# Writing out the batch loops of three engines, and a fourth bank for the up products: a transformer block with a mixture of experts on one core

## The chip, the cores and the metric

The kernel runs on one core of a Trainium2 chip. The metric is device time in microseconds for one launch. Five engines work side by side, each with its own instruction stream: TensorE (PE; its weight loads are PEld), VectorE (DVE), ScalarE (ACT), GpSimd (POOL) and SyncE (SP), which here only issues transfers. They meet through semaphores.

## What is computed

The input x is 8 batches of 1024 tokens of 128 channels in fp32. Layer 1 is attention with 16 heads of 8 channels, then a residual sum and a norm. Layer 2 is a mixture of 8 experts, of which each token takes 2, beside a shared expert, then again a residual sum and a norm:

```python
attn = softmax(einsum('bhnd,bhmd->bhnm', q * HD ** -0.5, k))
x = layernorm(x + (attn @ v) @ w_proj + b_proj)
shared = (silu(x @ sw1) * (x @ sw3)) @ sw2
s = sigmoid(x @ router_w.T)
comb = gates of the 2 experts with the largest s + router_bias
routed = sum_e comb[:, e] * (gelu(x @ ew1[e]) @ ew2[e])
x = layernorm(x + shared + routed)
```

## The kernel before

The kernel has three blocks that matter, each with one program per engine, and a barrier between blocks: the q, k and v products; attention; and the tail, which holds the experts. In the second and third block a program is a `body` that handles one batch. `rounds` (L36) writes the first and the last batch out and puts the six between into a hardware loop; `unrolled` (L46) writes all of them out:

```python
def rounds(eng, n, body):
    body(0, True, n == 1)
    if n > 2:
        with eng.Fori(1, n - 1) as it:
            body(it, False, False)
    if n > 1:
        body(n - 1, False, True)
```

In the loop the batch number is a register. Every semaphore value that depends on it (`count`, L24) is then calculated by the engine's own register instructions ahead of the wait. All five engines use `rounds` in both blocks.

**Attention.** For a pair of heads and 128 keys, TensorE makes the scores of 512 queries (`score_pair`, L774), ScalarE turns them into exponentials, 128x1024 at a time (L864), and TensorE multiplies these with the values (`weigh`, L790). Three pairs are in flight. A batch has 128 of ScalarE's exponentials. Between them run the "fronts" of the batch before, in four steps: transposes of the attention output (`turn_attn`, L508), projection (`project`, L515), transposes of the normed sum (`turn_x1`, L524) and router (`router`, L531). VectorE drains each of them; the router's logits go through a small Exp on ScalarE (L858), once per 512 tokens.

**The tail.** A chunk is 512 tokens, so there are 16, two per batch (`u`). Each has twelve up products, called rises here (`rise`, L1019: three products of 512 columns each into one PSUM bank), and nine down products, called falls (`fall`: fall 0 is the shared expert, L1045; falls 1 to 8 the experts, L1042). Rises 0 to 3 feed the shared expert: ScalarE takes the sigmoid of rises 0 and 2 (L1087), VectorE makes silu from it (L1142) and then gated, with rises 1 and 3 (L1148). Rises 4 to 11 go through Gelu on ScalarE (L1095) into `act_h`, a ring of three buffers. Each fall is added to `acc` on VectorE (L1116 for fall 0, L1119 for the others). The order on TensorE is written by hand: fall n stands behind rise n + 5, falls 7 and 8 behind rises 0 and 1 of the next chunk. Rises turn in the banks 2, 3 and 4 (`H_BANKS`), falls in 5, 6 and 7. A rise waits until the bank's last reader is done (`up_free`, three rises back). VectorE's order in a chunk is: add of fall 7, silu 0, gated 0, add 8, silu 1, gated 1, adds 0 to 6 with the statistics of the chunk before after add 2. GpSimd splits off the low part of the input (`xl`) and makes the final norm. The fronts of the last batch run within the first two chunks, in banks 0 (both transposes) and 1 (projection, router).

Of the kernel before, what the change touches and what calls it, by code (L numbers as in the profile page):

```python
# [12 lines left out]
P = 128  # L13
# [60 lines left out]
def seq_postln_moe_kernel(nc: bass.Bass, xT, x, w_qkv, w_proj, b_proj, router_wT, router_bias,  # L74
# [31 lines left out]
    with ExitStack() as top:  # L106
# [534 lines left out]
        with ExitStack() as ctx:  # L641
# [111 lines left out]
            def _(pe):  # L753
# [72 lines left out]
                def body(b, first, last):  # L826
# [16 lines left out]
                    if last:  # L843
                        turn(it, OCH - 1)
                rounds(pe, B, body)

            @block.scalar
            def _(act):
                def body(b, first, last):
                    for h in range(2):  # L850
                        it = b * 2 + h
                        for p in range(PAIRS):
                            s, pair = divmod(p, 2)
                            w, off = divmod(h * STEPS + s, NT)
                            if not first and w % STAGES == STAGES - 1 and off == NT - 1 and pair == 0:
                                n, c, stage, bank = front_of(b, w)
                                act.wait_ge(logits, n + 1)
                                act.activation(sg[:], psum[:, bank, 0:CT * E].rearrange("p (t e) -> p t e", e=E),  # L858
                                               ACT.Exp, scale=-1.0).then_inc(sig_out, 1)
                            act.wait_ge(scores, count(it, PAIRS, p + 1))  # L860
                            if pair == 0:

                                wait(act, pv, count(it, STEPS, s - EXP_SLOTS + 1))
                            act.activation(p_sb[:, s % EXP_SLOTS, 2 * pair:2 * pair + 2, :],  # L864
                                           psum[:, 2 * slot(p):2 * slot(p) + 2, :], ACT.Exp).then_inc(exps, 1)
                rounds(act, B, body)

            @block.vector
            def _(dve):
# [16 lines left out]
                def body(b, first, last):  # L886
# [27 lines left out]
                    if not first:  # L914
                        gates(dve, chain, (b - 1) * CH + 1, 1, b - 1, True)
                        assert chain.k == FRONT_STEPS
                rounds(dve, B, body)

        with ExitStack() as ctx:
            sig = sb("sig", [P, 2, NC], ctx=ctx)  # L920
            silu = sb("silu", [P, 2, NC], ctx=ctx)
            gated = sb("gated", [P, SB, NC], ctx=ctx)
            act_h = sb("act_h", [P, 3, NC], ctx=ctx)
            acc = sb("acc", [P, 2, CT, C], ctx=ctx)
# [20 lines left out]
            LAG = 2 * SB + 1  # L945
            H_BANKS = (2, 3, 4)
            Y_BANKS = (5, 6, 7)
# [62 lines left out]
            def _(pe):  # L1010
                def rise(it, u, n):

                    if n == 0:
                        pe.wait_ge(x_lo_out, count(it, CH, u + 1))
                    wait(pe, *up_free(it, u, n - 3))
                    block_of = n % 2 * SB + n // 2 if n < 2 * SB else n
                    cols = slice(block_of * P, (block_of + 1) * P)
                    for i, (w, x_part) in enumerate(((w_hi, xh), (w_hi, xl), (w_lo, xh))):
                        mm = pe.matmul(psum[:, H_BANKS[n % 3]], w[:, cols], x_part[:, u],  # L1019
                                       start=(i == 0), stop=(i == 2))  # L1020
                    mm.then_inc(up, 1)
# [9 lines left out]
                def fall(it, u, n):  # L1031

                    wait(pe, added, count(it, CH * DOWNS, DOWNS * u + n - 2))
                    if n == 0:
                        pe.wait_ge(gated_out, count(it, CH * SB, SB * (u + 1)))
                    else:
                        pe.wait_ge(gelu_out, count(it, CH * E, E * u + n))
                    y = banks(Y_BANKS[n % 3])
                    for t in range(CT):
                        tok = slice(t * P, (t + 1) * P)  # L1040
                        if n:
                            mm = pe.matmul(y[:, t], act_h[:, (n - 1) % 3, tok], e2[:, n - 1], start=True, stop=True)  # L1042
# [26 lines left out]
                rounds(pe, B, body)  # L1069

            @block.scalar
            def _(act):
# [8 lines left out]
                def body(it, first, last):  # L1081
                    for u in range(CH):
                        for s in range(SB):
                            act.wait_ge(up, count(it, CH * UPS, UPS * u + 2 * s + 1))

                            wait(act, silu_out, count(it, CH * SB, SB * u + s - 1))
                            act.activation(sig[:, s % 2], psum[:, H_BANKS[2 * s % 3]], ACT.Sigmoid).then_inc(sig_h, 1)  # L1087
                        for e in range(E):
                            if e == E // 2 + 1 and not (last and u == CH - 1):
                                split_hi(*((it, u + 1) if u + 1 < CH else (it + 1, 0)))  # L1090
                            act.wait_ge(up, count(it, CH * UPS, UPS * u + 2 * SB + e + 1))

                            user = e - 3 if e >= 3 else max(range(e, E, 3)) - E - 1
                            wait(act, down, count(it, CH * DOWNS, DOWNS * u + user + 2))
                            act.activation(act_h[:, e % 3], psum[:, H_BANKS[(2 * SB + e) % 3]],  # L1095
                                           ACT.Gelu).then_inc(gelu_out, 1)
                        if first:
                            act.wait_ge(logits, EARLY + u + 1)
                            act.activation(sg[:], psum[:, 1, 0:CT * E].rearrange("p (t e) -> p t e", e=E),
                                           ACT.Sigmoid).then_inc(sig_out, 1)  # L1100
                rounds(act, B, body)

            @block.vector
            def _(dve):
# [26 lines left out]
                def body(it, first, last):  # L1131
                    chain.begin(it, first, STATS_STEPS)
                    for u in range(CH):
# [4 lines left out]
                        for s in range(SB):  # L1138
                            if late:
                                add_expert(it, u - 1, late.pop(0))  # L1140
                            dve.wait_ge(sig_h, count(it, CH * SB, SB * u + s + 1))
                            dve.tensor_tensor(silu[:, s % 2], psum[:, H_BANKS[2 * s % 3]], sig[:, s % 2],  # L1142
                                              ALU.mult).then_inc(silu_out, 1)
# [3 lines left out]
                            wait(dve, down, count(it, CH * DOWNS, DOWNS * (u - 1) + 1))  # L1147
                            dve.tensor_tensor(gated[:, s], psum[:, H_BANKS[(2 * s + 1) % 3]], silu[:, s % 2],  # L1148
                                              ALU.mult).then_inc(gated_out, 1)
# [4 lines left out]
                        if first:  # L1154
                            first_sum(dve, fronts, m, u, 1)
                        take_comb(it, u)
# [10 lines left out]
                    if last:  # L1167
# [3 lines left out]
                        statistics(dve, chain, 1, acc[:, CH - 1])  # L1171
                rounds(dve, B, body)

# [29 lines left out]
```

## Time and profile before

| | us |
|---|---|
| median of 3 runs (1420.65 to 1421.34) | 1421.29 |
| profiled execution | 1418.3 |
| its span, first to last instruction | 1416.7 |
| busy: TensorE / its weight loads | 1306.6 / 601.1 |
| busy: ScalarE | 1125.7 |
| busy: VectorE | 520.5 |
| busy: GpSimd | 177.3 |

Attention runs from about 80 to 1052 us, the tail from 1059 to the end. Busy TensorE time is not TensorE at its peak, since the recorded ends of its matmuls are modelled and overlap. The idle time that a row names stands in brackets at its end, with the instruction that ended it. The granted clock is given in parts of full speed: 1.00 is 2.4 GHz and 0.50 is 1.2 GHz; a value between is a mean over both.

### The profile page before, as it was taken

The numbers are of one execution on the slowest core, as the hardware profiler recorded it, in microseconds if no ns is written. First come the engines' busy times: TensorE is split into PE (matmuls) and PEld (weight loads), VectorE is DVE, ScalarE is ACT, GpSimd is POOL, SyncE is SP. The second block draws the span as 40 slices with busy tenths as digits, with TensorE's granted clock in tenths as the row PEclk, the third lists the DMA queues.
The fourth block names the chain that finished last, engine by engine and source line by source line (L and its number), as shares of the span: only waits on it lengthen the run. The fifth ranks groups of instructions, "written<-read, shape, count | busy, mean of one in ns | idle before, by whom it ended". The sixth has DMA issues, their size and how long they took to land. (4 is left out here: it accounts for less than half of the span.)

```text
span 1416.7 us, 25732 instructions
## 1 busy us (share of the span) xinstructions
PE 1306.6 (92%) x8860; PEld 601.1 (42%) x8860; DVE 520.5 (37%) x1629; ACT 1125.7 (79%) x1306; POOL 177.3 (13%) x286
## 2 busy tenths in 40 slices
PE   7689999999998999999999899999977799889996
PEld 4322333332332333333233233333326687777775
DVE  4402013213232322322232133221326677777776
ACT  4569999999998999999899999999973344444442
POOL 0000010011001001100100100010011232233223
PEclk9989999999999999999999999999998899999998
DMA  6415203112310401131040213101100000000000
GB/s 206 148 32 168 61 27 114 36 36 72 105 34 28 123 27 59 49 105 35 28 123 28 61 46 105 34 27 38 31 0 1 8 16 8 15 15 15 7 15 23
DMA packets 38807, 74.68 MB, mean 53 GB/s; under 512 B 4000, under 2 KB 23328, under 8 KB 38688
## 3 DMA queue, kind: packets, MB, share of 16 engines
q1 hardware_dynamic: 37536, 68.90, 16.2%
q10 hardware_dynamic: 1152, 4.19, 0.8%
q8 instruction: 74, 1.21, 0.4%
q14 instruction: 45, 0.37, 0.1%
HBM read 39.53 MB, written 33.55 MB: 52 GB/s over the span
## 5 line engine op out<-in xcount | busy, mean ns | idle before, releaser
L864 ACT ACTIVATE p_sb<-psum 128x1024 f32<-128x1024 f32 x1024 | 942.9, 1080 | 36.6 <-PE psum L774 34.5
L790 PE MATMUL psum<-p_sb,v_w 128*32 128x512 f32 x4096 | 553.2, 612 | 0.7 <-ACT p_sb L864 0.7
L774 PE MATMUL psum<-q_sb,k_sb 32*128 32x512 f32 x2048 | 374.3, 500 | 25.8 <-ACT p_sb L864 22.1
L774 PEld LDWEIGHTS psum<-q_sb,k_sb 32*128 32x128 f32 x2048 | 162.2, 183 | 406.4 <-ACT p_sb L864 381.9
L1095 ACT ACTIVATE act_h<-psum 128x512 f32<-128x512 f32 x128 | 75.7, 598 | 131.5 <-PE psum L1019 131.3
L894 DVE COPY o_sb<-psum 128x512 f32<-128x512 f32 x64 | 44.3, 692 | 361.3 <-PE psum L790 361.3
L1119 DVE SCALAR_TENSOR_TENSOR acc<-psum,comb,acc 128x128 f32<-128x128 f32 x512 | 144.1, 345 | 34.5 <-PE psum L1042 25.9
L1042 PEld LDWEIGHTS psum<-e,act_h 128*128 128x128 f32 x1024 | 134.9, 194 | 11.9 <-issue 2.6
L1042 PE MATMUL psum<-e,act_h 128*128 128x128 f32 x1024 | 137.7, 278 | 0.0
L790 PEld LDWEIGHTS psum<-p_sb,v_w 128*32 128x32 f32 x4096 | 81.1, 108 | 128.5 <-issue 125.7
L1019 PE MATMUL psum<-xh,w_hi 128*128 128x512 f32 x192 | 94.9, 494 | 36.9 <-DVE silu L1142 29.2
L897 DVE RECIPROCAL r_sb<-psum 128x16 f32<-128x16 f32 x64 | 16.5, 258 | 243.0 <-PE psum L798 243.0
L1019 PE MATMUL psum<-xh,w_lo 128*128 128x512 f32 x192 | 77.4, 403 | 0.0
L1019 PE MATMUL psum<-xl,w_hi 128*128 128x512 f32 x192 | 77.3, 403 | 0.0
L627 POOL TENSOR_TENSOR rstd<-ve,neg_half 128x4 f32<-128x4 f32 x32 | 32.8, 1024 | 354.0 <-DVE ve L556 354.0
L1019 PEld LDWEIGHTS psum<-xh,w_hi 128*128 128x128 f32 x192 | 37.8, 197 | 55.1 <-DVE silu L1142 42.1
L798 PEld LDWEIGHTS psum<-ident,o_sb 128*128 128x128 f32 x256 | 27.0, 141 | 56.5 <-issue 56.5
L974 POOL TENSOR_TENSOR xl<-qk_all,xh 128x512 fp32r<-128x512 f32 x16 | 20.4, 1276 | 243.2 <-ACT xh L1077 243.2
L984 POOL TENSOR_SCALAR o_t<-acc,mean,rstd 128x128 f32<-128x128 f32 x64 | 50.2, 797 | 0.0
L726 POOL COPY v_w<-v_all 128x256 f32 (+1 forms) x32 | 12.8, 401 | 293.2 <-PE psum L790 293.2
L1095 ACT ACT_TABLE_LOAD x16 | 20.5, 1283 | 30.1 <-PE psum L1019 30.0
L798 PE MATMUL psum<-ident,o_sb 128*128 128x128 f32 x256 | 42.2, 287 | 0.9 <-DVE o_sb L894 0.9
(102 smaller groups left out, 835.1 us busy)
## 6 DMA issues: line engine op xcount, KB each, us to landing
q_sb<-q_rows SPq DMA_DIRECT2D x32, 512.0 KB, 3.9
q_rows<-parts SPq DMA_DIRECT2D x24, 512.0 KB, 4.9
k_rows<-parts SPq DMA_DIRECT2D x24, 512.0 KB, 5.1
k_sb<-k_rows SPq DMA_DIRECT2D x128, 96.0 KB
x_sb<-in_xT ACTq DMA_DIRECT2D x8, 512.0 KB, 4.8
q_rows<-bound SPq DMA_DIRECT2D x8, 512.0 KB, 4.2
x_t<-in_x SPq DMA_DIRECT2D x16, 256.0 KB, 3.7
result<-o_t SPq DMA_DIRECT2D x16, 256.0 KB, 2.3
```

The lines of the kernel that those rows point to most:

```text
L627: pool.tensor_tensor(rstd_2[:, which], ve_2[:, which], neg_half[:], ALU.pow).then_inc(std_out[which], 1)
L774: mm = pe.matmul(psum[:, 2 * slot(p) + hh], k_sb[rows, u, t * P:(t + 1) * P].bitcast(F32R), q_sb[rows, u, c * NC:(c + 1) * NC].bitcast(F32 ...
L790: mm = pe.matmul(psum[32 * j:32 * j + 32, 6 + o % 2], v_w[:, u, t, j, :], p_sb[:, s % EXP_SLOTS, j, :], start=(t == 0), stop=(t == NT - 1))
L798: mm = pe.transpose(psum[:, 6 + o % 2, t * P:(t + 1) * P], o_sb[:, o % 2, t * P:(t + 1) * P], ident[:])
L864: act.activation(p_sb[:, s % EXP_SLOTS, 2 * pair:2 * pair + 2, :], psum[:, 2 * slot(p):2 * slot(p) + 2, :], ACT.Exp).then_inc(exps, 1)
L894: dve.tensor_copy(o_sb[:, o % 2], psum[:, 6 + o % 2]).then_inc(o_out, 1)
L974: pool.tensor_tensor(xl[:, u % CH], kept_x1T(it, u), xh[:, u % CH], ALU.subtract).then_inc(x_lo_out, 1)
L984: ins = pool.tensor_scalar(o_t[:, v, t], acc[:, v, t], mean_2[:, 1, t:t + 1], rstd_2[:, 1, t:t + 1], ALU.subtract, ALU.mult)
L1019: mm = pe.matmul(psum[:, H_BANKS[n % 3]], w[:, cols], x_part[:, u], start=(i == 0), stop=(i == 2))
L1042: mm = pe.matmul(y[:, t], act_h[:, (n - 1) % 3, tok], e2[:, n - 1], start=True, stop=True)
L1095: act.activation(act_h[:, e % 3], psum[:, H_BANKS[(2 * SB + e) % 3]], ACT.Gelu).then_inc(gelu_out, 1)
L1119: ins = dve.scalar_tensor_tensor(out=acc[:, v, t], in0=y[:, t], scalar=comb[:, t, n - 1:n], in1=acc[:, v, t], op0=ALU.mult, op1=ALU.add)
```

## The change

The programs of TensorE, ScalarE and VectorE in attention and in the tail are written out for all 8 batches; SyncE and GpSimd keep their loops. The rises turn in four banks, 1 to 4, and a rise waits for the reader four back. All four steps of the last batch's fronts go to bank 0, and TensorE waits for the sigmoid of the chunk before ahead of the transposes. `act_h` has four buffers.

```diff
-                rounds(pe, B, body)
+                unrolled(B, body)
...
-                rounds(act, B, body)
+                unrolled(B, body)
...
-                rounds(dve, B, body)
+                unrolled(B, body)
...
-            act_h = sb("act_h", [P, 3, NC], ctx=ctx)
+            act_h = sb("act_h", [P, 4, NC], ctx=ctx)
...
-            H_BANKS = (2, 3, 4)
+            H_BANKS = (1, 2, 3, 4)
...
-                    wait(pe, *up_free(it, u, n - 3))
+                    wait(pe, *up_free(it, u, n - 4))
...
-                        mm = pe.matmul(psum[:, H_BANKS[n % 3]], w[:, cols], x_part[:, u],
+                        mm = pe.matmul(psum[:, H_BANKS[n % 4]], w[:, cols], x_part[:, u],
...
                             if first and n == 1:
+                                pe.wait_ge(sig_out, m)
                                 turn_attn(pe, m, 0)
                             if first and n == 2 * SB - 1:
-                                project(pe, m, 1, range(CT))
+                                project(pe, m, 0, range(CT))
...
                             if first and n == UPS - 2:
-                                router(pe, m, 1, range(CT))
+                                router(pe, m, 0, range(CT))
...
-                            user = e - 3 if e >= 3 else max(range(e, E, 3)) - E - 1
+                            user = e - 4 if e >= 4 else e - 4 - 1
```

The three replacements of `rounds` occur once in attention and once in the tail; silu, gated, sigmoid, Gelu and the falls index the rings with 4 in place of 3 in the same way.

ScalarE, attention, the end of a batch. Before, at the end of the loop body (L858 is the Exp of the router's logits, L864 the big exponential):

```order
L858 ACTIVATE sg<-psum 128x32 [waits logits]
L860 REGISTER_ALU
L33 REGISTER_ALU [waits scores]
L864 ACTIVATE p_sb<-psum 128x1024 [waits pv]
L860 REGISTER_ALU
L864 ACTIVATE p_sb<-psum 128x1024 [waits scores]
L40 REGISTER_ALU
L40 COMPARE_AND_BRANCH
L864 ACTIVATE p_sb<-psum 128x1024 [waits pv,scores]
```

The same place after the change, at the end of batch 1:

```order
L858 ACTIVATE sg<-psum 128x32 [waits logits]
L864 ACTIVATE p_sb<-psum 128x1024 [waits pv,scores]
L864 ACTIVATE p_sb<-psum 128x1024 [waits scores]
L864 ACTIVATE p_sb<-psum 128x1024 [waits pv,scores]
L864 ACTIVATE p_sb<-psum 128x1024 [waits scores]
```

The branch back and the register instructions are gone; the next batch's first exponential follows in the stream.

VectorE, tail, the step from one chunk to the next within a batch (L1119 are an expert's adds). Before, inside the loop:

```order
L1111 REGISTER_ALU [waits added]
L1119 SCALAR_TENSOR_TENSOR acc<-psum,comb,acc 128x128 [waits down]
L1119 SCALAR_TENSOR_TENSOR acc<-psum,comb,acc 128x128 x3
L1141 REGISTER_ALU [waits added]
L1142 TENSOR_TENSOR silu<-psum,sig 128x512 [waits sig_h]
L1145 REGISTER_ALU [waits silu_out]
L1148 TENSOR_TENSOR gated<-psum,silu 128x512 [waits down,up]
L1111 REGISTER_ALU
L1119 SCALAR_TENSOR_TENSOR acc<-psum,comb,acc 128x128 [waits down]
```

The same place after the change, where lines stand one further down:

```order
L1120 SCALAR_TENSOR_TENSOR acc<-psum,comb,acc 128x128 [waits down,added]
L1120 SCALAR_TENSOR_TENSOR acc<-psum,comb,acc 128x128 x3
L1143 TENSOR_TENSOR silu<-psum,sig 128x512 [waits sig_h,added]
L1149 TENSOR_TENSOR gated<-psum,silu 128x512 [waits down,up,silu_out]
L1120 SCALAR_TENSOR_TENSOR acc<-psum,comb,acc 128x128 [waits down]
L1120 SCALAR_TENSOR_TENSOR acc<-psum,comb,acc 128x128 x3
L1143 TENSOR_TENSOR silu<-psum,sig 128x512 [waits sig_h,added]
```

The arithmetic is the same and in the same order; the register instructions are gone, and the waits that they carried stand on the operations.

TensorE, tail, from rise 3 to fall 0 of a chunk (three L1019 rows are a rise, L1045 is the first product of fall 0). Before, inside the loop:

```order
L1019 MATMUL psum<-xh,w_hi 128x512 [waits silu_out]
L1019 MATMUL psum<-xl,w_hi 128x512
L1019 MATMUL psum<-xh,w_lo 128x512
L1019 MATMUL psum<-xh,w_hi 128x512 [waits gated_out]
L1019 MATMUL psum<-xl,w_hi 128x512
L1019 MATMUL psum<-xh,w_lo 128x512
L33 REGISTER_ALU
L1019 MATMUL psum<-xh,w_hi 128x512 [waits silu_out]
L1019 MATMUL psum<-xl,w_hi 128x512
L1019 MATMUL psum<-xh,w_lo 128x512
L33 REGISTER_ALU
L1045 MATMUL psum<-s,gated 128x128 [waits gated_out,added]
```

After the change:

```order
L1019 MATMUL psum<-xh,w_hi 128x512 [waits gelu_out]
L1019 MATMUL psum<-xl,w_hi 128x512
L1019 MATMUL psum<-xh,w_lo 128x512
L1019 MATMUL psum<-xh,w_hi 128x512 [waits silu_out]
L1019 MATMUL psum<-xl,w_hi 128x512
L1019 MATMUL psum<-xh,w_lo 128x512
L1019 MATMUL psum<-xh,w_hi 128x512 [waits gated_out]
L1019 MATMUL psum<-xl,w_hi 128x512
L1019 MATMUL psum<-xh,w_lo 128x512
L1045 MATMUL psum<-s,gated 128x128 [waits gated_out,added]
```

Rises 3, 4 and 5 each wait for one reader earlier than before; fall 0 waits for the same gated as before and has not moved.

## Rows read from the trace of the kernel before

**Rows 1.** Timeline of ScalarE: Exp of the router's logits (start, length, instruction, idle before).

```profile
317.05 0.20 ACT L858 ACTIVATE sg<-psum 128x32 f32<-128x32 f32 x1 [0.29 <-PE psum L531]
...
871.13 0.20 ACT L858 ACTIVATE sg<-psum 128x32 f32<-128x32 f32 x1 [0.29 <-PE psum L531]
...
989.64 0.20 ACT L858 ACTIVATE sg<-psum 128x32 f32<-128x32 f32 x1 [0.29 <-PE psum L531]
```

**Rows 2.** Windows: busy us by engine, PE clock, DMA share, GB/s; five edges, then exit.

```profile
317.21:329.15 11.94, 8.58 (x60) 2.42 (x62) 0.98 (x3) 8.67 (x11) 2.89 (x3) 0.86 0.28 82
439.41:451.92 12.51, 8.62 (x60) 2.42 (x62) 0.98 (x3) 8.68 (x11) 2.89 (x3) 0.86 0.26 79
562.18:574.65 12.47, 8.63 (x60) 2.40 (x62) 0.98 (x3) 8.67 (x10) 2.89 (x3) 0.86 0.27 79
684.91:696.71 11.80, 8.62 (x60) 2.57 (x62) 0.98 (x3) 8.55 (x11) 2.89 (x3) 0.86 0.28 83
806.98:820.28 13.30, 9.03 (x60) 2.50 (x62) 0.98 (x3) 8.66 (x10) 2.89 (x3) 0.74 0.25 74
930.54:942.50 11.96, 11.38 (x84) 3.57 (x86) 4.42 (x15) 11.96 (x15) 2.88 (x3) 1.00 0.26 78
```

**Rows 3.** Timeline of TensorE and SyncE's queue at the first edge.

```profile
318.17 1.87 SPq L213 DMA_DIRECT2D k_sb<-k_rows  x4
...
319.72 1.06 PE L790 MATMUL psum<-p_sb,v_w 128*32 128x512 f32 x8
...
323.56 0.84 PE L774 MATMUL psum<-q_sb,k_sb 32*128 32x512 f32 x4 [2.77 <-ACT p_sb L864]
```

**Rows 4.** Timeline of TensorE: fall 0 of seven chunks.

```profile
1132.95 1.95 PE L1045 MATMUL psum<-s,gated 128*128 128x128 f32 x16
...
1213.36 2.02 PE L1045 MATMUL psum<-s,gated 128*128 128x128 f32 x16
...
1233.25 2.02 PE L1045 MATMUL psum<-s,gated 128*128 128x128 f32 x16
...
1253.58 2.02 PE L1045 MATMUL psum<-s,gated 128*128 128x128 f32 x16
...
1353.97 2.02 PE L1045 MATMUL psum<-s,gated 128*128 128x128 f32 x16
...
1373.45 2.02 PE L1045 MATMUL psum<-s,gated 128*128 128x128 f32 x16
...
1392.33 2.02 PE L1045 MATMUL psum<-s,gated 128*128 128x128 f32 x16
```

**Rows 5.** Window of the written-out interval: PE, PEld, DVE, ACT, POOL, clock.

```profile
1373.45:1392.33 18.88, 17.92 (x117) 15.38 (x117) 14.93 (x49) 9.06 (x13) 5.62 (x7) 1.00 0.05 15
```

**Rows 6.** Timeline of VectorE inside the loop: twenty adds (five experts), first silu.

```profile
1222.55 6.13 DVE L1119 SCALAR_TENSOR_TENSOR acc<-psum,comb,acc 128x128 f32<-128x128 f32 x20
1228.80 0.69 DVE L1142 TENSOR_TENSOR silu<-psum,sig 128x512 f32<-128x512 f32 x1
```

**Rows 7.** Timeline of VectorE in the last batch, same place, and the second gated.

```profile
1382.48 5.77 DVE L1119 SCALAR_TENSOR_TENSOR acc<-psum,comb,acc 128x128 f32<-128x128 f32 x20
1388.28 0.69 DVE L1142 TENSOR_TENSOR silu<-psum,sig 128x512 f32<-128x512 f32 x1
...
1391.49 0.69 DVE L1148 TENSOR_TENSOR gated<-psum,silu 128x512 f32<-128x512 f32 x1
```

**Rows 8.** Timeline of TensorE: three starts after an idle piece.

```profile
691.09 0.62 PE L774 MATMUL psum<-q_sb,k_sb 32*128 32x512 f32 x4 [2.60 <-ACT p_sb L864]
...
1169.39 0.50 PE L1019 MATMUL psum<-xh,w_hi 128*128 128x512 f32 x1 [1.17 <-DVE silu L1142]
...
1391.51 0.50 PE L1019 MATMUL psum<-xh,w_hi 128*128 128x512 f32 x1 [0.79 <-DVE silu L1142]
```

**Rows 9.** Timeline of ScalarE and TensorE: first chunk's sigmoid, second chunk's transposes.

```profile
1089.98 0.20 ACT L1099 ACTIVATE sg<-psum 128x32 f32<-128x32 f32 x1
...
1091.06 0.60 PE L508 MATMUL psum<-ident,a_t 128*128 128x128 f32 x4
```

More of the change, by code:

```diff
@@ L1041, in fall @@
                         if n:
-                            mm = pe.matmul(y[:, t], act_h[:, (n - 1) % 3, tok], e2[:, n - 1], start=True, stop=True)
+                            mm = pe.matmul(y[:, t], act_h[:, (n - 1) % 4, tok], e2[:, n - 1], start=True, stop=True)
                         else:
@@ L1068, in body @@
                             fall(it, CH - 1, n)
-                rounds(pe, B, body)
+                unrolled(B, body)
             @block.scalar
@@ L1086, in body @@
                             wait(act, silu_out, count(it, CH * SB, SB * u + s - 1))
-                            act.activation(sig[:, s % 2], psum[:, H_BANKS[2 * s % 3]], ACT.Sigmoid).then_inc(sig_h, 1)
+                            act.activation(sig[:, s % 2], psum[:, H_BANKS[2 * s % 4]], ACT.Sigmoid).then_inc(sig_h, 1)
                         for e in range(E):
@@ L1091, in body @@
                             act.wait_ge(up, count(it, CH * UPS, UPS * u + 2 * SB + e + 1))
-                            user = e - 3 if e >= 3 else max(range(e, E, 3)) - E - 1
+                            user = e - 4 if e >= 4 else e - 4 - 1
                             wait(act, down, count(it, CH * DOWNS, DOWNS * u + user + 2))
-                            act.activation(act_h[:, e % 3], psum[:, H_BANKS[(2 * SB + e) % 3]],
+                            act.activation(act_h[:, e % 4], psum[:, H_BANKS[(2 * SB + e) % 4]],
                                            ACT.Gelu).then_inc(gelu_out, 1)
@@ L1098, in body @@
                             act.wait_ge(logits, EARLY + u + 1)
-                            act.activation(sg[:], psum[:, 1, 0:CT * E].rearrange("p (t e) -> p t e", e=E),
+                            act.activation(sg[:], psum[:, 0, 0:CT * E].rearrange("p (t e) -> p t e", e=E),
                                            ACT.Sigmoid).then_inc(sig_out, 1)
-                rounds(act, B, body)
+                unrolled(B, body)
             @block.vector
@@ L1141, in body @@
                             dve.wait_ge(sig_h, count(it, CH * SB, SB * u + s + 1))
-                            dve.tensor_tensor(silu[:, s % 2], psum[:, H_BANKS[2 * s % 3]], sig[:, s % 2],
+                            dve.tensor_tensor(silu[:, s % 2], psum[:, H_BANKS[2 * s % 4]], sig[:, s % 2],
                                               ALU.mult).then_inc(silu_out, 1)
@@ L1147, in body @@
                             wait(dve, down, count(it, CH * DOWNS, DOWNS * (u - 1) + 1))
-                            dve.tensor_tensor(gated[:, s], psum[:, H_BANKS[(2 * s + 1) % 3]], silu[:, s % 2],
+                            dve.tensor_tensor(gated[:, s], psum[:, H_BANKS[(2 * s + 1) % 4]], silu[:, s % 2],
                                               ALU.mult).then_inc(gated_out, 1)
@@ L1154, in body @@
                         if first:
-                            first_sum(dve, fronts, m, u, 1)
+                            first_sum(dve, fronts, m, u, 0)
                         take_comb(it, u)
@@ L1171, in body @@
                         statistics(dve, chain, 1, acc[:, CH - 1])
-                rounds(dve, B, body)
+                unrolled(B, body)
 def kernel(L0_attn_x, L0_attn_w_qkv, L0_attn_w_proj, L0_attn_b_proj, L0_ffn_router_w, L0_ffn_router_bias,
```

## The prediction

> **What bounds the kernel now.** I read the windows and the timeline of ScalarE first, because ScalarE is the busiest engine of the long first stage. The reader should follow the small Exp on the router's logits (L858). It comes twice per batch and so serves as a clock of the attention block. From the end of batch 1 to the middle of batch 6 it advances 871.13 - 317.05 = 554.08 us in 4.5 batches; from the middle of batch 6 to the middle of batch 7, where ScalarE, TensorE and VectorE leave their loops, one batch takes 118.51 us [rows 1]. ScalarE is never idle there: in the 11.96 us after the exit it is busy for all 11.96 [rows 2]. So attention is bound by ScalarE's 1024 big exponentials, except after five loop edges. In the 11.8 to 13.3 us after each edge it works only 8.55 to 8.68 us [rows 2].
>
> At an edge the three engines jump back to the loop's first instruction. TensorE finishes the old batch's products at about 320.8 and issues the next scores only at 323.56 [rows 3]. Its granted clock then falls to the lower level: 0.86 to 0.74 as a mean over these stretches, against 1.00 after the exit [rows 2].
>
> In the tail I read the start of each chunk's shared-expert down product (L1045, "fall 0"). One chunk is 512 tokens, two chunks are a batch. The 12 intervals from 1132.95 to 1373.45 take 240.50 us, 20.04 each; 19.89 inside a loop body, 20.33 over an edge; the next one, wholly in written-out code, takes 18.88 [rows 4]. In that 18.88 TensorE is busy 17.92, VectorE 14.93, ScalarE 9.06 [rows 5]. Yet the chain runs through VectorE for most of it: experts' adds, silu, gated, and only then fall 0. VectorE idles only while it waits for falls 0 to 2.
>
> **Part 1, attention written out.** Entry to and exit from the loop remain straight code in both kernels, and the exit costs nothing visible. The change removes five backward jumps on each of three engines. At the exit's pace 4.5 batches take 4.5 x 118.51 = 533.30, so the edges cost 554.08 - 533.30 = **20.8 us**, 4.2 each. The idle ScalarE time of the five stretches (11.94 - 8.67, 12.51 - 8.68, 12.47 - 8.67, 11.80 - 8.55, 13.30 - 8.66) sums to 18.8, my lower end [rows 2]. I take 20.8, since work at the lowered clock belongs to the edge. The upper end adds 3.0, the distance between the profiled execution (1418.3) and the median (1421.29), in case that sits in the edges.
>
> The register instructions that also go are worth nothing here: a batch with them and one without keep the same pace, ScalarE covering them. SyncE and GpSimd keep their loops. The k transfer that SyncE issues at 318.17 [rows 3] has its like after the exit, with a DMA share of 0.26 there and 0.25 to 0.28 where an edge stalls [rows 2], so transfers are not what stalls.
>
> A rule speaks against this term. In these rows an edge costs 4.2 us. The Trainium skill, "Advanced Engine Details and Errata", Control Flow Timing, puts an unconditional branch at about 51 ns and a compare-and-branch at about 108 ns; by it five edges would give back some 0.8 us, and the sum would be about 17 (rival 1). The measured stretches decide, because they hold all that follows a jump.
>
> **Part 2, the tail written out.** Before, VectorE calculates a register ahead of almost every semaphore wait (the order shows it). The last batch has none of that. Twenty adds and the step to the first silu take 1228.80 - 1222.55 = 6.25 us in the loop [rows 6] and 1388.28 - 1382.48 = 5.80 in the last batch [rows 7]; the rest of the 19.89 - 18.88 = 1.01 is the same saving at other waits. Straight code thus gives 18.88 per interval, edges included.
>
> **Part 3, four banks and four activation buffers.** An up product ("rise") now waits for the reader of the bank four back, not three. Rise 3 no longer waits for silu 0, and rise 5 waits for gated 0 in place of silu 1: its 0.79 us idle [rows 8] goes. But fall 0 still stands behind the second gated, and no rise is moved in front of a fall. That gated starts at 1391.49 and takes 0.69, so it ends at 1392.18 [rows 7]; fall 0 starts at 1392.33 now [rows 4]. A rise that silu 1 frees starts 0.02 us after VectorE's next instruction does [rows 7, 8], so I let fall 0 follow after 0.06: 1392.24, a gain of 0.09 per chunk. Bounds: 0, and 0.15 (no delay at all). What is late next is VectorE, as before. The fourth act_h buffer removes waits of Gelu for older falls; ScalarE works 9.06 of 18.88 us, nothing waits for it, and I cost it at nothing.
>
> The steady chunk is then 18.88 - 0.09 = 18.79, and 12 of them 225.5: 240.5 - 225.5 = **15.0 us**. The last interval gives 0.1. The one into the first loop iteration I cannot read from a like row, as it holds the fronts; it has the same register work and one loop entry, so I give it a mean interval's gain, 20.04 - 18.79 = **1.25** (0 to 2.5).
>
> The added wait stands ahead of the transposes of the second chunk. Queued behind it is all TensorE work, and VectorE's adds wait for that. It wants the sigmoid of the first chunk, which runs at 1089.98 and takes 0.20, while the transposes start at 1091.06 [rows 9]: 0.9 us to spare, cost nothing. Projection and router move into the transposes' bank. Each of these steps already waits for the drain of the one before, so this costs nothing either; without that cover it would be a wait for one VectorE pass over such a tile, 0.69 us as silu takes [rows 7], twice per chunk.
>
> **Sum.** 20.8 + 15.0 + 0.1 + 1.25 = 37.2 us. Against the profiled execution, 1418.3 - 37.2 = 1381.1; against the median, which is 3.0 above it, 1421.3 - 37.2 = **1384.1 us**.
>
> **Rivals.**
> 1. *The edges stay.* The stall could come from what SyncE and GpSimd do at the same batch boundary, since both keep their loops. For it: the q and k transfers are issued just there. Against: the same transfers after the exit go with no idle ScalarE. Time: 1384.1 + 20.8 = 1405.
> 2. *The tail gains less.* The interval that ends in the last batch takes 1373.45 - 1353.97 = 19.48 [rows 4], and only one full interval is as short as 18.88. If 19.48 is the general rate, the 12 give 240.5 - 233.8 = 6.7: 1392. Against: that interval's first part still ran in the loop.
> 3. *TensorE becomes the bound.* Were the four banks to hide all its waits, a chunk would take TensorE's 17.92 [rows 5]: 240.5 - 215.0 = 25.5, and 0.96 in the last interval: 1373. Against: fall 0 keeps its place behind gated.
> 4. *Slower: TensorE's idle time is joined and its clock falls in every chunk.* Now the waits are spread before rises 3, 4 and 5; with four banks about 1 us (18.79 - 17.92 = 0.9) lies in one piece ahead of fall 0. For it: after a piece of 2.60 us the clock fell [rows 8]. Against: pieces of 1.17 us recur in the loop [rows 8], and in the written-out chunk the clock stays at 1.00 [rows 5]. Price: a granted 0.86 over 11.80 us is about 3.3 us at half speed, 0.74 over 13.30 about 6.9 [rows 2]. Half of it is lost in each of 13 chunks: 21 us (1406) or 45 us (1429). It makes the kernel slower from 37.2 / 13 = 2.9 us lost per chunk, 5.7 us at the lower level. The Trainium skill, "TensorE: Matmul & The Clock Gate", A second HAM failure mode: psum-queue depth-cycling, reports a kernel that turned its products through PSUM banks and idled so often between groups that the clock swung between its two levels; by that rule it is this rival's time. The rows of the tail, which turn through three banks at 1.00, do not agree with it so far.
>
> **How the numbers follow.** Forecast 0.70, rival 2 0.12, rival 1 0.07, rival 4 0.07, rival 3 0.04. The forecast's own range is 1379 (edges at 23.8, entry 2.5, bank gain 0.15) to 1389 (edges at 18.8, entry 0, bank gain 0). I give 1376 to 1398: it holds the forecast and rival 2 and leaves out 0.18. A measurement here tells 0.2% (2.8 us) from no change. Faster: all but most of rival 4, 0.95. Rival 4 splits into 0.02 faster, 0.01 same, 0.04 slower.
>
> **What would show it.** Right: the profile after has no idle ScalarE after any batch boundary, and the two router Exps of a batch lie 59.2 us apart throughout; fall 0 repeats every 18.8 us from the first batch to the last; VectorE's twenty adds take 5.8 us in each chunk; TensorE's idle time lies in one piece ahead of fall 0, at clock 1.00. Wrong: idle ScalarE at the boundaries (rival 1), intervals near 19.5 (2) or 17.9 (3), granted clock below 1.00 in the tail's windows (4).

## The result, and the profile after

The changed kernel takes **1384.18 us** (median of 4 runs, 1382.06 to 1385.36) against 1420.97 for the kernel before in the same comparison (4 runs, 1418.75 to 1421.34): a ratio of 0.9743, 95% interval 0.9725 to 0.976, or 36.8 us less. Its profiled execution takes 1383.07 us, with a span of 1381.4; that is 35.2 and 35.3 us below the one before.

The page's busy times after come first, then three of its costliest groups:

```profile
PE 1287.3 (93%) x8860; PEld 599.8 (43%) x8860; DVE 519.8 (38%) x1629; ACT 1120.8 (81%) x1305; POOL 177.4 (13%) x286
...
L864 ACT ACTIVATE p_sb<-psum 128x1024 f32<-128x1024 f32 x1024 | 940.7, 1087 | 17.8 <-PE psum L774 17.8
...
L774 PE MATMUL psum<-q_sb,k_sb 32*128 32x512 f32 x2048 | 373.8, 495 | 11.3 <-ACT p_sb L864 11.3
...
L1045 PE MATMUL psum<-s,gated 128*128 128x128 f32 x256 | 32.2, 279 | 21.7 <-DVE gated L1149 21.7
```

No engine does much less work. What changed is idle time: ScalarE's big exponentials wait for 17.8 us, all of it one wait at the start of attention (36.6 in all before), and TensorE has a new wait of 21.7 us ahead of fall 0.

**Attention after.** ScalarE's timeline, the router's Exp after batch 1 and in the middle of batch 7:

```profile
316.49 0.20 ACT L858 ACTIVATE sg<-psum 128x32 f32<-128x32 f32 x1 [0.29 <-PE psum L531]
316.58 13.85 ACT L864 ACTIVATE p_sb<-psum 128x1024 f32<-128x1024 f32 x15
...
967.52 0.20 ACT L858 ACTIVATE sg<-psum 128x32 f32<-128x32 f32 x1 [0.29 <-PE psum L531]
```

Windows over two batch boundaries of the kernel after (length, then busy time of PE, PEld, DVE, ACT and POOL, granted clock, DMA share, GB/s), and then 12 chunks of the tail and one chunk:

```profile
316.65:328.61 11.96, 11.28 (x84) 3.38 (x84) 4.61 (x16) 11.96 (x15) 2.92 (x3) 1.00 0.24 77
435.02:446.98 11.96, 11.28 (x84) 3.38 (x84) 4.60 (x16) 11.96 (x15) 2.92 (x3) 1.00 0.26 78
1109.46:1338.00 228.54, 210.07 (x1392) 186.18 (x1392) 181.17 (x587) 107.46 (x156) 67.43 (x84) 1.00 0.05 15
1166.68:1185.75 19.07, 17.51 (x117) 15.52 (x117) 15.11 (x49) 8.96 (x13) 5.62 (x7) 1.00 0.05 15
```

Where the five edges stood [rows 2], ScalarE is now busy for all 11.96 us at clock 1.00. The 11 steps of one half batch between the Exps at 316.49 and 967.52 take 651.03 us; before, they took 989.64 - 317.05 = 672.59 [rows 1]. That is **21.56 us**.

**The tail after.** TensorE's timeline, fall 0 of six chunks:

```profile
1078.33 1.95 PE L1045 MATMUL psum<-s,gated 128*128 128x128 f32 x16
...
1109.46 2.02 PE L1045 MATMUL psum<-s,gated 128*128 128x128 f32 x16 [1.60 <-DVE gated L1149]
...
1128.54 2.02 PE L1045 MATMUL psum<-s,gated 128*128 128x128 f32 x16 [1.56 <-DVE gated L1149]
...
1147.62 2.02 PE L1045 MATMUL psum<-s,gated 128*128 128x128 f32 x16 [1.54 <-DVE gated L1149]
...
1338.28 2.02 PE L1045 MATMUL psum<-s,gated 128*128 128x128 f32 x16 [1.57 <-DVE gated L1149]
...
1357.16 2.02 PE L1045 MATMUL psum<-s,gated 128*128 128x128 f32 x16 [1.39 <-DVE gated L1149]
```

The 12 intervals that took 240.50 us [rows 4] take 1338.28 - 1109.46 = 228.82, **11.7 us** less: 19.07 each, over batch edges and inside batches alike. The last stays at 18.88. VectorE's timeline in one such chunk shows what lies before the adds and what after them:

```profile
1173.14 0.87 DVE L545 BATCH_NORM_STATS2 st<-acc 128x6 f32<-128x128 f32 x4
1174.05 1.25 DVE L549 TENSOR_TENSOR mean<-st 128x4 f32<-128x4 f32 x1
1175.22 0.15 DVE L550 TENSOR_TENSOR apart<-st 128x4 f32<-128x4 f32 x1
...
1175.90 5.77 DVE L1120 SCALAR_TENSOR_TENSOR acc<-psum,comb,acc 128x128 f32<-128x128 f32 x20
...
1184.91 0.69 DVE L1149 TENSOR_TENSOR gated<-psum,silu 128x512 f32<-128x512 f32 x1
```

GpSimd's timeline in the same place:

```profile
1174.01 1.27 POOL L974 TENSOR_TENSOR xl<-qk_all,xh 128x512 fp32r<-128x512 f32 x1 [12.51 <-ACT xh L1078]
```

The reader should see two things. The twenty adds take 5.77 us, as in the last batch before [rows 7]. And an operation on 4 columns, L549, takes 1.25 us where its like, L550, takes 0.15: it ends at 1175.30, just after GpSimd's `xl` does (1175.28).

The whole span, by stretch (us):

| stretch | before | after | less |
|---|---|---|---|
| start to the Exp after batch 1 | 317.05 | 316.49 | 0.56 |
| to the Exp in the middle of batch 7 | 672.59 | 651.03 | 21.56 |
| to fall 0 of the first chunk | 78.65 | 79.11 | -0.46 |
| first two intervals of the tail (fronts) | 64.66 | 62.83 | 1.83 |
| 12 intervals | 240.50 | 228.82 | 11.68 |
| last interval | 18.88 | 18.88 | 0.00 |
| to the end | 24.37 | 24.24 | 0.13 |
| span | 1416.7 | 1381.4 | 35.3 |

The wait that the change adds cost nothing here: the first chunk's sigmoid ended at 1067.15, and the transposes behind the wait started at 1068.02 with no idle piece ahead of them.

### The profile page after: what moved, and what is told of

Same layout as the page of the kernel before. It is cut to its first block and busy times, and to the rows that moved or that the text cites. A ratio compares the mean times of both kernels' runs of the same rounds, so it can differ in the third digit from the quotient of the medians.

```text
span 1381.4 us, 23224 instructions
## 1 busy us (share of the span) xinstructions
PE 1287.3 (93%) x8860; PEld 599.8 (43%) x8860; DVE 519.8 (38%) x1629; ACT 1120.8 (81%) x1305; POOL 177.4 (13%) x286
## 5 line engine op out<-in xcount | busy, mean ns | idle before, releaser
L864 ACT ACTIVATE p_sb<-psum 128x1024 f32<-128x1024 f32 x1024 | 940.7, 1087 | 17.8 <-PE psum L774 17.8
L790 PE MATMUL psum<-p_sb,v_w 128*32 128x512 f32 x4096 | 545.5, 605 | 0.7 <-ACT p_sb L864 0.7
L790 PEld LDWEIGHTS psum<-p_sb,v_w 128*32 128x32 f32 x4096 | 80.6, 108 | 126.4 <-issue 122.6
L1019 PE MATMUL psum<-xh,w_hi 128*128 128x512 f32 x192 | 89.6, 467 | 10.5 <-POOL xl L974 7.7
L1019 PE MATMUL psum<-xl,w_hi 128*128 128x512 f32 x192 | 76.5, 399 | 0.0
L1019 PE MATMUL psum<-xh,w_lo 128*128 128x512 f32 x192 | 76.2, 397 | 0.0
L1045 PE MATMUL psum<-s,gated 128*128 128x128 f32 x256 | 32.2, 279 | 21.7 <-DVE gated L1149 21.7
L1088 ACT ACTIVATE sig<-psum 128x512 f32<-128x512 f32 x32 | 19.1, 598 | 38.6 <-PE psum L1019 38.5
L1019 PEld LDWEIGHTS psum<-xh,w_hi 128*128 128x128 f32 x192 | 37.6, 196 | 14.8 <-POOL xl L974 7.9
```

What stands on the lines that cost most here:

```text
L790: mm = pe.matmul(psum[32 * j:32 * j + 32, 6 + o % 2], v_w[:, u, t, j, :], p_sb[:, s % EXP_SLOTS, j, :], start=(t == 0), stop=(t == NT - 1))
L1019: mm = pe.matmul(psum[:, H_BANKS[n % 4]], w[:, cols], x_part[:, u], start=(i == 0), stop=(i == 2))
```

## The experiments

All times are medians; the kernel before was run beside each of the three groups and took 1421.8, 1421.55 and 1422.31 us. My theory was the prediction's: edges in attention, VectorE's register work in the tail, little from the banks.

### Attention alone, tail alone, banks alone, unrolling without banks

The attention written out, all else as before (the same line for `act` and `dve`):

```
 attention, tensor:
-                rounds(pe, B, body)
+                unrolled(B, body)
```

> Kernel before with the attention programs of TensorE, ScalarE and VectorE written out; the tail keeps its loops and three banks. Theory: the backward jumps cost 4.2 us each, so 20.8 to 21.6 us faster than before (about 1400), no idle ScalarE at any batch boundary, tail intervals 19.9 and 20.3 as before. Rival (the edge stalls come from the loops that SyncE and GpSimd keep): within 3 us of before. Rival (part of the gain of the changed kernel in attention came from the other parts): clearly under 18 us.

Measured: 1397.05 us (1395.46 to 1397.86), ratio 0.9826 [0.9797, 0.9855]. No idle time is left at the boundaries, and the stretch from 316.56 to 967.59 takes 651.03, 21.56 less than before. By medians it is 24.8 less. The edges differ between executions, which can account for the gap: in the profiled executions of two runs below that keep the attention of the kernel before, the same stretch took 679.07 us (the tail alone) and 675.33 (VectorE's tail alone), against 672.59. The tail keeps its 19.88 and 20.32. SyncE and GpSimd still loop here, so the first rival falls.

The same edit in the tail alone, with three banks as before:

> Kernel before with the tail programs of TensorE, ScalarE and VectorE written out; attention keeps its loops, three banks. Theory: fall 0 repeats every 19.07 us for 12 intervals as with four banks, 11.7 us faster than before, and up to 1 us more at the loop entry; without the gain of the four banks in the first two chunks about 1409. Rival (the banks carried part of the steady gain): intervals of 19.4 or more, less than 8 us faster. By the working of the prediction, intervals of 18.88 and 14 us faster.

Measured: 1409.64 us (1408.47 to 1414.1), ratio 0.9924 [0.9899, 0.995], 12.2 us less. Fall 0 repeats every 19.07 us, as in the changed kernel, and the last interval is 18.88. So the 19.07 is there without the fourth bank.

Four banks and four buffers with every loop kept (the changed kernel with `rounds` put back in its six places):

```
-                unrolled(B, body)
+                rounds(pe, B, body)
```

> The changed kernel with all six programs back in loops, so four banks and four activation buffers alone. Theory: within 2.5 us of before (1419 to 1421), intervals 19.9 inside a body and 20.3 over an edge. Rival (with register work in the way, earlier rises matter more): more than 4 us faster than before. Rival (joined idle time lets the clock fall): slower than before, granted clock under 1.00 in the tail.

Measured: 1424.02 us (10 runs, 1423.07 to 1431.98), ratio 1.0027 [1.0006, 1.0047]: a little slower than before. TensorE's timeline of this kernel, fall 0 of four chunks:

```profile
1174.17 2.05 PE L1045 MATMUL psum<-s,gated 128*128 128x128 f32 x16 [1.76 <-DVE gated L1149]
...
1194.00 3.48 PE L1045 MATMUL psum<-s,gated 128*128 128x128 f32 x16 [1.77 <-DVE gated L1149]
...
1215.91 2.05 PE L1045 MATMUL psum<-s,gated 128*128 128x128 f32 x16 [1.77 <-DVE gated L1149]
...
1235.73 2.05 PE L1045 MATMUL psum<-s,gated 128*128 128x128 f32 x16 [1.76 <-DVE gated L1149]
```

Windows of the same kernel after the second of them (columns as above):

```profile
1194.00:1195.00 1.00, 1.00 (x6) 1.00 (x7) 0.03 (x1) 0.00 (x0) 0.00 (x0) 0.68 0.00 0
1195.00:1197.00 2.00, 2.00 (x11) 2.00 (x11) 0.00 (x0) 0.00 (x0) 0.00 (x0) 0.50 0.00 0
1197.00:1198.00 1.00, 1.00 (x6) 0.86 (x5) 0.37 (x1) 0.00 (x0) 0.00 (x0) 0.62 0.00 0
```

This is the fourth rival's mechanism, and it is real: TensorE's idle pieces are joined ahead of fall 0, the clock falls to its lower level (0.50), and fall 0 takes 3.48 us in place of 2.05. It happened at 1194.00, 1275.84 and 1357.67; the intervals that follow are 21.91, 21.90 and 21.12 us long where others are 19.83 or 20.3. (The interval from 1131.98 is long too, 21.87, but there the clock stood at 0.50 before the idle piece ahead of fall 0, in the window 1130.50 to 1131.90; with three banks the run with ScalarE's attention alone has a like interval there, 21.70.) With three banks and the loops, the 12 chunks of the kernel before ran at 1.00. The Trainium skill, "TensorE: Matmul & The Clock Gate", A second HAM failure mode: psum-queue depth-cycling, tells of such swings; these rows agree, the windows of the changed kernel (1.00 over 12 chunks) do not. In the loop's chunks the piece is 1.76 or 1.77 us, without the loops 1.54 to 1.60. Yet the length does not decide alone: the three falls came behind pieces of 1.76 and 1.77, and eight others of 1.76 or 1.77 passed without a fall. What decides is open.

Everything written out, with three banks and three buffers. This is the kernel before with its six programs written out, so the fronts have their second bank again and the added wait is gone; against the changed kernel, in part:

```
-            act_h = sb("act_h", [P, 4, NC], ctx=ctx)
+            act_h = sb("act_h", [P, 3, NC], ctx=ctx)
...
-            H_BANKS = (1, 2, 3, 4)
+            H_BANKS = (2, 3, 4)
```

> The changed kernel with three banks and three activation buffers as before, all else written out. Theory: the steady interval stays 19.07, since fall 0 follows the second gated by 0.84 us with three banks and with four; only the first two chunks lose the 1 to 2 us that the earlier rise 3 gives them, so 1385 to 1387. Rival (the banks matter): 0.2 us or more per interval, over 3 us slower than the changed kernel.

Measured: 1386.07 us (1385.67 to 1386.27), ratio 0.9753 [0.9725, 0.9781]. The changed kernel, timed in another group, is 1.9 us below it. The first three intervals are 31.89, 31.85 and 19.72, against 31.70, 31.13 and 19.08 with four banks: 1.55 us. After that both repeat at 19.07. So the banks, with what goes with them, help in the chunks with the fronts and the one after them, and nowhere else. In the second of these intervals TensorE's idle piece ahead of a rise that waits for silu is 2.85 us long with four banks (up to 1106.16) and 3.53 with three (up to 1107.39).

### Which engine's loop costs the time

TensorE's attention written out, ScalarE and VectorE looping:

```
 attention, tensor only:
-                rounds(pe, B, body)
+                unrolled(B, body)
```

> Only TensorE's attention loop is written out; ScalarE and VectorE keep theirs, and the tail is as before. If the edge is TensorE's jump alone (it issued the first scores of the new batch at 323.56, late), the idle ScalarE time of the edges goes, the router Exps of the mid batches lie 59.2 us apart, and the time falls by about 21 us, to about 1400. If ScalarE's own jump costs too (in the kernel before, ScalarE stood for 1.07 us at 320.22 although its scores were there), about 1 us of each of the five edges stays, with no fall of TensorE's clock behind it: about 16 us faster, 1405. If each engine's jump hides behind another's, nothing is won: 1421.

Measured: 1417.66 us (10 runs, 1413.14 to 1419.46), ratio 0.9973 [0.996, 0.9987]. The two larger gains that I had in mind missed; the third case, in which one jump hides behind another, is the nearest. ScalarE's timeline at the first edge of this kernel, and TensorE's:

```profile
317.46 1.94 ACT L864 ACTIVATE p_sb<-psum 128x1024 f32<-128x1024 f32 x2
321.32 6.52 ACT L864 ACTIVATE p_sb<-psum 128x1024 f32<-128x1024 f32 x7 [1.92 <-PE psum L790]
```

```profile
319.45 0.51 PE L774 MATMUL psum<-q_sb,k_sb 32*128 32x512 f32 x4 [0.76 <-ACT p_sb L864]
319.89 1.06 PE L790 MATMUL psum<-p_sb,v_w 128*32 128x512 f32 x8
322.49 0.49 PE L774 MATMUL psum<-q_sb,k_sb 32*128 32x512 f32 x2 [1.53 <-ACT p_sb L864]
```

ScalarE stops at 319.40 and goes on at 321.32, though its scores were in place by 319.96. The row names the product L790, but the exponential needs only the product of four steps earlier (`EXP_SLOTS` is 4). ScalarE's branch stands at 317.81, and the register instruction behind it, which waits for nothing, at 321.13. So the stop is its own jump; 1.9 us of it show as idle time, as exponentials issued before the branch still ran. TensorE has nothing left to do and waits, and then its clock falls: a window of this kernel a little later reads

```profile
324.97:327.73 2.76, 2.76 (x16) 0.66 (x13) 0.00 (x0) 2.76 (x4) 0.00 (x0) 0.50 0.00 0
```

The five edges of this execution still cost 3.2 to 4.5 us each, measured as the excess over 59.25 from one Exp to the next.

ScalarE's attention written out, TensorE and VectorE looping (the same edit on `act`):

> Only ScalarE's attention loop is written out; TensorE and VectorE keep theirs, and the tail is as before. If TensorE's jump is what the edge costs, it stays: ScalarE then stands for some 2.8 us before TensorE's first scores of the batch in place of 1.07 and the rest, the clock falls as before, and the time is 1421 or up to 5 us less (five times 1.07). If ScalarE's jump started the stall, it goes: about 1400.

Measured: 1421.34 us (10 runs, 1420.21 to 1424.71), ratio 1.0006 [0.9991, 1.0022]: nothing won. TensorE's timeline at the first edge:

```profile
320.12 1.07 PE L790 MATMUL psum<-p_sb,v_w 128*32 128x512 f32 x8
324.09 0.62 PE L774 MATMUL psum<-q_sb,k_sb 32*128 32x512 f32 x4 [2.90 <-issue]
```

Here TensorE is the one that jumps: 2.90 us in which it waited for nothing that the profile shows.

Both of them written out, VectorE looping:

> TensorE's and ScalarE's attention written out, VectorE's attention loop kept, the tail as in the kernel before. Writing out TensorE alone or ScalarE alone won next to nothing, as either one's jump stops the other. Theory: the jumps of these two are the whole edge; with both gone the router Exps are 59.2 us apart throughout and the time is that of the attention written out on all three, 1397. Rival: VectorE's jump holds the pair too (TensorE waits for its o_norm once per four steps), some 1 to 4 us per edge stay, and the time is 1402 to 1417.

Measured: 1397.38 us (1397.08 to 1397.59), ratio 0.9828 [0.981, 0.9846], the same as with all three. ScalarE's timeline of this kernel:

```profile
316.85 0.20 ACT L858 ACTIVATE sg<-psum 128x32 f32<-128x32 f32 x1 [0.29 <-PE psum L531]
...
967.93 0.20 ACT L858 ACTIVATE sg<-psum 128x32 f32<-128x32 f32 x1 [0.29 <-PE psum L531]
```

These are 651.08 us apart. The edge therefore belongs to TensorE and ScalarE together, and VectorE's jump costs nothing in attention.

The trace of the kernel before shows why, in the rows of the loop's own instructions (L40; PEldq, ACTq and DVEq are the instruction streams of TensorE, ScalarE and VectorE; then come the shortest, median and longest duration in ns, first and last start). First attention's five jumps:

```profile
L40 ACTq COMPARE_BRANCH  x5: 45/45/54, 317.5 to 807.3; - x5
L40 PEldq COMPARE_BRANCH  x5: 3782/4442/4862, 319.4 to 809.2; - x5
L40 ACTq FUSED_REGOPS  x5: 59/59/59, 320.0 to 809.8; - x5
L40 DVEq COMPARE_BRANCH  x5: 56/56/63, 334.2 to 825.3; - x5
L40 DVEq FUSED_REGOPS  x5: 74/74/80, 334.5 to 825.6; - x5
```

Then TensorE's branches in the tail, of which the sixth leaves the loop:

```profile
L40 PEldq COMPARE_BRANCH  x6: 76/208/237, 1163.3 to 1364.5; - x6
```

TensorE's branch back takes 3.8 to 4.9 us in attention and about 0.2 in the tail. ScalarE's next instruction stands 2.5 to 3.5 us behind its branch (317.55 to 320.03 at the first), VectorE's 0.3. The DMA view of TensorE's first branch (319.43 to 323.38) has on the queue for instructions:

```profile
q8 instruction: 1, 0.02, 1.6%
```

That is one packet of 16 KB (0.02 MB in this row). Each of TensorE's five long branches has one; the short ones in the tail have none, and from 1190 to 1360 the looping tail moved no packet on these queues at all. So TensorE's long jumps go with a fetch of code, and its short ones do without. Whose code a packet holds the trace does not say.

VectorE's tail alone written out, TensorE and ScalarE looping there, three banks:

```
 tail, vector only:
-                rounds(dve, B, body)
+                unrolled(B, body)
```

> Only VectorE's tail is written out; TensorE and ScalarE keep their loops there, three banks as before. If the tail's gain is VectorE's register work ahead of its waits, twenty adds take 5.8 us in every chunk, fall 0 repeats every 19.1 to 19.4 us, and the kernel is 9 to 12 us faster: 1410 to 1413. If the jumps of TensorE and ScalarE at the batch edges count for much, the interval over an edge stays some 0.4 us above the other and the gain is 6 to 9 us. If register work on TensorE or ScalarE sets the interval, it stays near 20: 1419 to 1422.

Measured: 1408.99 us (1408.14 to 1409.97), ratio 0.9913 [0.9893, 0.9933], 12.6 us less: all that the tail gives with three engines written out. TensorE's timeline, fall 0 of three chunks in a row:

```profile
1193.61 2.02 PE L1045 MATMUL psum<-s,gated 128*128 128x128 f32 x16
...
1212.68 2.02 PE L1045 MATMUL psum<-s,gated 128*128 128x128 f32 x16
...
1231.76 2.02 PE L1045 MATMUL psum<-s,gated 128*128 128x128 f32 x16
```

The interval is 19.07 and 19.08, with TensorE and ScalarE still looping. So the tail's gain is VectorE's alone, and the loops of the other two cost nothing there. An interval inside a loop body has no jump in it, and it fell from 19.89 to 19.07: 0.82 us of register work. Over an edge, 20.33 before, the jump and what stands around it add some 0.44 once per batch.

### Why 19.07 and not 18.8

The changed kernel, with GpSimd's tail written out too:

```
 tail, gpsimd:
-                rounds(pool, B, body)
+                unrolled(B, body)
```

> The changed kernel, with GpSimd's tail written out as well. Theory: the steady interval of 19.07 against the 18.88 of the last batch is GpSimd's register work, which starts its multiplication of the chunk late, so that VectorE's statistics (1.25 us against 1.06) are held until it ends. Then the statistics take about 1.06 in every chunk, the interval is 18.88, and the kernel is 2.3 us faster than the changed one: about 1382. Rival: the last batch is short for another reason (no next chunk's transfers or projections beside it); the interval stays at 19.07 and the time at 1384.

Measured: 1382.18 us (5 runs, 1381.38 to 1382.87), ratio 0.9727 [0.9711, 0.9744], 2.0 below the changed kernel's 1384.18 (timed beside other runs of the kernel before, as the next two). Fall 0 repeats every 18.88 us. VectorE's timeline and GpSimd's, same place in the chunk:

```profile
1174.09 1.05 DVE L549 TENSOR_TENSOR mean<-st 128x4 f32<-128x4 f32 x1
```

```profile
1173.85 1.28 POOL L974 TENSOR_TENSOR xl<-qk_all,xh 128x512 fp32r<-128x512 f32 x1 [12.40 <-ACT xh L1078]
```

`xl` starts 0.24 us ahead of L549 in place of 0.04, ends that much earlier against it, and L549 is 0.20 shorter: again it ends with `xl` (at 1175.14 and 1175.13).

The changed kernel, with ScalarE's copy of the next chunk, and so `xl`, one Gelu later:

```
-                            if e == E // 2 + 1 and not (last and u == CH - 1):
+                            if e == E // 2 + (1 if first else 2) and not (last and u == CH - 1):
```

> The changed kernel, with ScalarE's copy of the next chunk one Gelu later in every tail batch but the first, so that GpSimd's multiplication of that chunk (xl, 1.27 us) starts about 1.6 us later and meets VectorE's adds in place of its statistics. Theory: the small statistics operation that took 1.25 us was held by xl and now takes about 0.2; five adds follow some 0.7 to 1.05 us earlier (the last of them then waits for fall 7), and fall 0 repeats every 18.0 to 18.4 us: 9 to 14 us faster than the changed kernel, 1370 to 1375. Rival: whatever VectorE does beside xl is held, the adds too; the interval stays at 19.07 and the time at 1384. Second rival: xl comes too late for the first up product of the next chunk, and the kernel is slower than 1384.

Measured: **1377.05 us** (5 runs, 1375.75 to 1377.26), ratio 0.9683 [0.9668, 0.9699], 7.1 below the changed kernel. Fall 0 repeats every 18.43 us. VectorE's timeline:

```profile
1172.89 0.17 DVE L549 TENSOR_TENSOR mean<-st 128x4 f32<-128x4 f32 x1
...
1173.66 4.62 DVE L1120 SCALAR_TENSOR_TENSOR acc<-psum,comb,acc 128x128 f32<-128x128 f32 x16
1178.74 1.12 DVE L1120 SCALAR_TENSOR_TENSOR acc<-psum,comb,acc 128x128 f32<-128x128 f32 x4 [0.46 <-PE psum L1042]
```

GpSimd's timeline:

```profile
1174.43 1.28 POOL L974 TENSOR_TENSOR xl<-qk_all,xh 128x512 fp32r<-128x512 f32 x1 [12.67 <-ACT xh L1078]
```

L549 now takes 0.17, and the adds beside `xl` keep their pace (16 in 4.62, 20 in 5.77). The mechanism is as expected; the size is at the edge of it (18.43 for 18.0 to 18.4, 7.1 us for 9 to 14), because the last add of the five now waits 0.46 us for fall 7, so only 0.64 of some 1.1 us reach fall 0.

Both of these together:

> The same later copy, and GpSimd's tail written out too. Theory: once the statistics no longer meet xl, it does not matter when xl starts within 0.2 us, so the interval is that of the later copy alone and the time equal to it within 1 us. Rival (the statistics are held in either place): 2 us faster than the later copy alone, as writing out GpSimd's tail was worth 2.0 us before.

Measured: **1375.47 us** (5 runs, 1375.28 to 1376.55), ratio 0.9676 [0.966, 0.9691]. The interval is 18.44, as with the later copy alone. The difference of 1.6 us between the two medians lies between my two expectations; their intervals overlap, and the spans of the two profiled executions differ by 0.3 (1374.0 and 1373.7). Both versions beat both kernels of this study.

## Why the prediction was right, and where it was not

The predicted time, 1384.1 us, is within 0.1 of the measured one. That closeness is luck, since errors of its terms cancel: the edges gave more than forecast, the tail less, and the offset shrank.

- **The edges** (20.8 predicted). By the same rows the stretch gained 21.56, and the attention written out alone gives the same 21.56 in its profiled execution, 24.8 by medians. All signs named for this part were met: no idle ScalarE at a boundary, Exps 59.2 apart, clock 1.00. The prediction put the stall on TensorE's late scores with the clock behind it. That was half of it. Each of TensorE and ScalarE stops at its own jump, with about 2 to 3 us of idle time to show for it, either stop empties the pipeline of three pairs, and the clock falls after it. So writing out one of the two wins 3.9 us or nothing, and both together win all. The Trainium skill, "Runtime: NRT & Kernel Launch", Instruction fetch mechanics, says that a taken branch to code outside the instruction pages that are held must fetch it first; the trace agrees, with a packet of 16 KB in each of TensorE's five branches of 3.8 to 4.9 us and none in those of 0.2. By the times of the Trainium skill, "Advanced Engine Details and Errata", Control Flow Timing, 51 and 108 ns, the gain was put at an estimated 0.8 us; the branch rows of TensorE in attention differ from that, and the runs gave 21.56 and more.
- **The tail** (15.0 for 12 intervals). This is the step that failed: it measured 11.7, 19.07 per interval for a predicted 18.79. The difference of 0.28 has two parts. *First*, the 0.09 from the banks is not there. Fall 0 takes `gated` as an operand of its own, and from the start of the second gated to fall 0 it is 0.84 us in both kernels (1391.49 to 1392.33 [rows 4, 7], 1184.91 to 1185.75). With three banks and all else written out the interval is 19.07 as well. So fall 0 was bound by gated all along, and it follows the end of gated by 0.15, where the prediction let it follow by 0.06. The wait of rise 5, 0.79 [rows 8], was only spent earlier, and without it TensorE waits at fall 0 instead. *Second*, 0.19 is a term that I did not have. The last batch, from which I took 18.88, is straight code on GpSimd too, which the change leaves looping. Its register work starts `xl` later, and the statistics are held until `xl` ends. The run with GpSimd's tail written out gave the 18.88 back. Of the 11.7, some 0.6 is the banks' in the first interval (19.72 with three, 19.08 with four).
- **What the tail's gain is.** The prediction credited VectorE's register work, with 0.45 of the 1.01 seen in the adds. The run with VectorE's tail alone written out gives the same interval, so what the steady interval gained is VectorE's loop: 0.82 of the 1.01, the rest being GpSimd's.
- **The first two intervals.** The 1.25 was predicted for the second, the one into the loop. In these two executions that one did not shrink: it starts at 1102.06 before and at 1078.33 after, so it went from 30.89 to 31.13, and the first gave the 1.83 and more, 33.78 to 31.70. But both vary where the tail's code is the same: in four other runs with the tail of the kernel before, the first took 31.69 to 32.39 and the second 31.88 to 32.38, together 63.73 to 64.77. What repeats is the second with VectorE's tail written out: 31.13 to 31.16 in four kernels with four banks, 31.76 to 31.85 in three with three. So the fourth bank gives about 0.7 here, where I had costed it at nothing.
- **The joined idle piece** was predicted near 1 us and measured 1.54 to 1.60: TensorE is busy for 17.51 of 19.07, and the rest, 1.56, is in this piece. The clock stayed at 1.00. The fourth rival did not come here, but with the loops kept it did.
- **The offset.** The prediction took the profiled execution 3.0 us below the median and let it stay. After, it is 1.1. By the profile the gain was 35.2, 2.0 short of the sum of 37.2; the medians moved by 36.8. Part of the agreement is thus the smaller offset. It fits the edges, whose cost differs between executions of the looping kernel, as the prediction's upper bound allowed.

## What to carry to other kernels

Here a loop edge between two engines that feed each other in a short ring cost the pause of whichever jumped, so write out every engine of such a ring or none. An engine whose branch rows show a short jump may keep its loop: VectorE's in attention (0.3 us) and TensorE's in the tail (0.2) cost nothing. When a steady rate is read from a stretch of straight code, ask which other engines are in straight code there and will not be after the change. In the steady chunks the freed PSUM bank moved a wait for an operand and did not shorten it: look for the operand before the bank.

## What the runs showed of the hardware

- A VectorE operation of 128x4 with both inputs in SBUF took 1.25 us beside a GpSimd operation on 128x512, ended within 0.02 us of it, and took 0.17 us without it. Adds with one input in PSUM were not held (0.288 us each beside `xl` and without it). The Trainium skill, "SBUF — State Buffer", SBUF: two separate sides, says that VectorE with two SBUF inputs and GpSimd share a pair of ports as a lock for a whole instruction; these rows agree with it to 0.02 us.
- A loop's branch back took TensorE 3.8 to 4.9 us in attention, with a 16 KB packet on the instruction queue in each of the five, and 0.2 us in the tail, with none.
- With four banks and the loops kept, the clock fell to its lower level after three idle pieces of 1.76 and 1.77 us and not after eight others of 1.76 or 1.77; in 12 chunks of the changed kernel it did not fall after 1.54 to 1.60.
